# Column hats moved to GpSimd and two PSUM banks to one multiplication

## The diff under test

GpSimd makes the hats of the first three groups as min(d, 1) - 1, which is the hat with opposite sign, between its other work; ScalarE keeps the last group. The contraction weights of those taps are multiplied by -1 once. VectorE multiplies two banks with one instruction and frees both at its end. `PLAN` puts five distance chunks into the first tile of a step and four into the second, where they were four and five. Before the loop VectorE makes all four groups of the first fill.

```diff
-PLAN = ((0, 1, None, 2, 3, None), (4, 5, 6, 7, 8, None))
+PLAN = ((0, 1, 2, 3, 4, None), (5, 6, 7, 8, None, None))
...
+POOL_GROUPS = len(GROUPS) - 1
...
+                def distances_made(fill, k):
+                    pool.wait_ge(s["abs_done"], fill * len(CHUNKS) + (SEED + GROUPS[k][-1] + 1))
+
+                def column_hats(parity, k):
+
+                    c, e = CHUNKS[GROUPS[k][0]][0], sum(CHUNKS[GROUPS[k][-1]])
+                    hat = hat_fill(parity)[:, c:e]
+                    nc.gpsimd.tensor_scalar(hat, hat, 1.0, 1.0, ALU.min, ALU.subtract).then_inc(s["hat_done"], 1)
...
                             row_begin(tile, fill0 + step + 1)
+                            distances_made(fill0 + step + 1, 0)
                             half_sum(used0 + step * 12 + 4 + K)
+                            column_hats(1 - u, 0)
+                            distances_made(fill0 + step + 1, 1)
                             row_end(tile, 1 - u, fill0 + step + 1, used0 + step * 12 + 4)
+                            column_hats(1 - u, 1)
+                            distances_made(fill0 + step + 1, 2)
                             half_sum(used0 + step * 12 + 4 + (HALVES + 1) * K)
+                            column_hats(1 - u, 2)
...
                             absolute(1 - u, nfill, used, (0, 1))
                             row_absolute(nfill)
-                            column_hat(1 - u, nfill, GROUPS[0])
                             values(event0 + step * STEP)
                             absolute(1 - u, nfill, used, (2, 3))
                             row_hat(nfill)
                             absolute(1 - u, nfill, used, (4,))
-                            column_hat(1 - u, nfill, GROUPS[1])
                             absolute(1 - u, nfill, used, (5, 6))
-                            column_hat(1 - u, nfill, GROUPS[2])
...
+                link(nc.vector.tensor_scalar(WT0[:, 0:2, :], WT0[:, 0:2, :], -1.0, None, ALU.mult))
...
-                    for half in range(HALVES):
-                        for ky in range(K):
-                            k = half * K + ky
-                            dve.wait_ge(s["z_ready"], SEED + n0 + k + 1)
-                            z = Z_BANK[(t * 6 + k) % 4][:, 0:BANK_COLS]
...
-                            ins.then_inc(s["z_free"], 1)
+                    for k in range(0, HALVES * K, 2):
+                        dve.wait_ge(s["z_ready"], SEED + n0 + k + 2)
+                        bank = (t * 6 + k) % 4
+                        nc.vector.tensor_tensor(
+                            prod[:, k * BANK_COLS:(k + 2) * BANK_COLS].rearrange("p (k m r w) -> p k m r w", k=2, m=nb, w=w),
+                            PBZ[:, bank:bank + 2, 0:BANK_COLS].rearrange("p k (m r w) -> p k m r w", m=nb, w=w),
+                            rowh[:, k * nb * w:(k + 2) * nb * w].rearrange("p (k m w) -> p k m w", k=2, m=nb
+                                                                           ).unsqueeze(3).to_broadcast([P, 2, nb, CG, w]),
+                            ALU.mult).then_inc(s["z_free"], 2)
...
-                                            pe.wait_ge(s["hat_done"], SEED + (nfill - 1) * len(GROUPS) + NEEDS[k])
+                                            if NEEDS[k] <= POOL_GROUPS:
+                                                pe.wait_ge(s["hat_done"], SEED + (nfill - 1) * POOL_GROUPS + NEEDS[k])
+                                            else:
+                                                pe.wait_ge(s["hat_last"], SEED + nfill)
```

More of the change, by code:

```diff
@@ L221, in build @@
         TMASK = sb("TMASK", [P, 1])
-        PB = [ctx.enter_context(nc.psum_tensor(f"PB{n}", [P, 512], f32)) for n in range(8)]
+        PBD = [ctx.enter_context(nc.psum_tensor(f"PB{n}", [P, 512], f32)) for n in range(2)]
+        PBZ = ctx.enter_context(nc.psum_tensor("PBZ", [P, 4, 512], f32))
+        PBT = [ctx.enter_context(nc.psum_tensor(f"PB{n}", [P, 512], f32)) for n in range(6, 8)]
+        PB = PBD + [PBZ[:, n, :] for n in range(4)] + PBT
         D_BANK, Z_BANK, T_BANK, W_BANK = PB[0:2], PB[2:6], PB[6], PB[7]
@@ L244, in build @@
         conv2_mm = sem("conv2_mm")
+        hat_begun = sem("hat_begun")
         stored = sem("stored")
@@ L249, in build @@
                   "far_ready", "far_t", "flag_ready", "flag_b", "rel_ready", "d_ready",
-                  "abs_done", "hat_begun", "hat_done", "row_sub", "row_abs", "row_hat", "row_ready", "z_free", "z_ready",
+                  "abs_done", "hat_done", "hat_last", "row_sub", "row_abs", "row_hat", "row_ready", "z_free", "z_ready",
                   "half_sum", "val_ready", "t_ready", "vt_done", "w_ready", "y_done", "y_zero", "res_mm", "x_done", "x_added")
@@ L255, in build @@
                    "y_done", "half_added", "half_done", "rest_added", "win_added", "x_done")
-        SEEDED0 = ("abs_done", "hat_done", "row_ready", "z_ready", "val_ready", "t_ready", "vt_done", "w_ready", "y_done")
+        SEEDED0 = ("abs_done", "hat_done", "hat_last", "row_ready", "z_ready", "val_ready", "t_ready", "vt_done", "w_ready", "y_done")
         SEEDED_R = ("px_turned", "abs_done", "hat_done", "z_ready", "sum_ready", "y_done", "half_added", "win_added")
@@ L501, in column_hat @@
                 nc.scalar.activation(hat[:, c:e], hat[:, c:e], ACT.Relu, bias=PONE, scale=-1.0
-                                     ).then_inc(S0["hat_done"], 1)
+                                     ).then_inc(S0["hat_last"], 1)
             def row_absolute(fill, part=slice(0, STEP)):
@@ L528, in sample @@
                     event0 = act.snap(v * (TILES + 1))
-                    absolute(0, fill0, done0, range(4))
-                    column_hat(0, fill0, GROUPS[0])
-                    absolute(0, fill0, done0, (4, 5))
+                    act.wait_ge(S0["hat_done"], fill0 * POOL_GROUPS + SEED)
+                    absolute(0, fill0, done0, range(6))
                     row_absolute(fill0, slice(0, 1))
@@ L538, in sample @@
                     row_hat(fill0, slice(1, 2))
-                    act.wait_ge(S0["hat_done"], SEED + fill0 * len(GROUPS) + len(GROUPS) - 1)
-                    column_hat(0, fill0, GROUPS[-1])
                     with act.Fori(0, STEPS // 2) as i:
@@ L754, in tile_step @@
                     dve.wait_ge(s["val_ready"], SEED + tiles * HALVES)
-                    for half in range(HALVES):
-                        for ky in range(K):
-                            k = half * K + ky
-                            dve.wait_ge(s["z_ready"], SEED + n0 + k + 1)
-                            z = Z_BANK[(t * 6 + k) % 4][:, 0:BANK_COLS]
[L760 to L767, removed]
-                            ins.then_inc(s["z_free"], 1)
+                    rowh = ROWH[:, parity, 0:STEP * NREL * w].rearrange("p (t n) -> p t n", t=STEP)[:, t, :]
+                    prod = PROD[:, :, :].rearrange("p h n -> p (h n)")
+                    for k in range(0, HALVES * K, 2):
[7 more added lines that the diff above has]
+                            ALU.mult).then_inc(s["z_free"], 2)
                     for half, rows in ((1, w), (0, w // 2)):
@@ L779, in tile_step, with first_hats @@
                             AX.X, ALU.add).then_inc(s["val_ready"], 1)
[L781 to L791, removed]
+                def first_hats(fill, v):
+                    for k, g in enumerate(GROUPS):
+                        hat = HAT[:, CHUNKS[g[0]][0]:sum(CHUNKS[g[-1]])]
+                        dve.wait_ge(s["abs_done"], SEED + fill * len(CHUNKS) + g[-1] + 1)
+                        if k < POOL_GROUPS:
+                            nc.vector.tensor_scalar(hat, hat, 1.0, 1.0, ALU.min, ALU.subtract).then_inc(s["hat_done"], 1)
+                        else:
+                            nc.vector.tensor_scalar(hat, hat, 1.0, -1.0, ALU.min, ALU.mult).then_inc(hat_begun, 1)
+                            dve.wait_ge(hat_begun, v + 1)
+                            nc.vector.tensor_scalar(hat, hat, 1.0, None, ALU.add).then_inc(s["hat_last"], 1)
                 def add_result(event, e, tpar):
@@ L800, in sample @@
                 fills = dve.snap(far * ((NWIN - 1) * (STEPS + 1)) + (STEPS + 1))
-                row_end, hat_end = dve.snap(fills * STEP + SEED), dve.snap(fills * len(GROUPS) + SEED)
+                row_end, hat_end = dve.snap(fills * STEP + SEED), dve.snap(fills * POOL_GROUPS + SEED)
                 with dve.Fori(0, far * (NWIN - 1) + 1) as v:
@@ L806, in sample @@
                     tile0 = dve.snap(v * TILES)
-                    first_hats(fill0, v * len(GROUPS[1:-1]))
+                    first_hats(fill0, v)
                     with dve.Fori(0, B) as b:
@@ L822, in sample @@
                         dve.wait_ge(s["row_ready"], SEED + (fill0 + STEPS + 1) * STEP)
-                        dve.wait_ge(s["hat_done"], SEED + (fill0 + STEPS + 1) * len(GROUPS))
+                        dve.wait_ge(s["hat_done"], SEED + (fill0 + STEPS + 1) * POOL_GROUPS)
```

(2 more changed lines are left out.)

## What the kernel has to compute

```python
v = ((1 - wy) * (1 - wx))[:, :, :, None] * corner(y0, x0) + ((1 - wy) * wx)[:, :, :, None] * corner(y0, x0 + 1) + (wy * (1 - wx))[:, :, :, None] * corner(y0 + 1, x0) + (wy * wx)[:, :, :, None] * corner(y0 + 1, x0 + 1)
...
val = _bilinear(fg, py, px) * mask[:, :, :, None]
wr = dcn_w.reshape(G, CG, CG, K * K)
out = jnp.einsum('bgtchw,goct->bgohw', val, wr) + dcn_b.reshape(1, G, CG, 1, 1)
```

## Where the time went without the edit

| | |
|---|---|
| median of 3 runs | 536.86 us (534.16 to 537.72) |
| profiled execution | 532.73 us, its span 530.9 us |
| TensorE matmul busy | 473.8 us, 89% |
| VectorE busy | 420.2 us, 79% |
| ScalarE busy | 389.7 us, 73% |
| GpSimd busy | 270.8 us, 51% |
| granted TensorE clock, mean | 0.964 of full speed |
| from 90 to 120 us, in the loop of block 1 | TensorE 30.00, VectorE 27.14, ScalarE 28.03, GpSimd 18.60 us busy; clock 1.00 |

### Its profile

The page is one execution under the profiler, slowest core; times in us unless marked ns, Lnnn a source line. Parts: engine busy times, 40 slices in busy tenths (PEclk is TensorE's granted clock), DMA queues, the critical chain, the costliest instruction groups (busy, mean ns, idle before and its releaser), DMA issues.

```text
span 530.9 us, 11373 instructions
## 1 busy us (share of the span) xinstructions
PE 473.8 (89%) x3335; PEld 416.4 (78%) x3335; DVE 420.2 (79%) x670; ACT 389.7 (73%) x523; POOL 270.8 (51%) x188
## 2 busy tenths in 40 slices
PE   1696999999999999999984999999958799999993
PEld 0682999999999999999983457999953346899993
DVE  4897589989899998888995155999993426599997
ACT  4686899999999999999984387877730246787770
POOL 7144666666666666666645400777650000267773
PEclk9997799999999999999995999999997999999998
DMA  4700000000000000000000000000000000000000
GB/s 136 245 3 1 1 2 1 0 0 0 0 0 0 0 0 0 0 0 0 0 0 1 0 0 1 2 0 0 0 1 0 0 1 0 2 1 0 0 1 40
DMA packets 2927, 5.82 MB, mean 11 GB/s; under 512 B 809, under 2 KB 1772, under 8 KB 2906
## 3 DMA queue, kind: packets, MB, share of 16 engines
q1 hardware_dynamic: 2380, 5.07, 3.1%
q10 hardware_dynamic: 528, 0.52, 0.3%
HBM read 4.02 MB, written 0.52 MB: 9 GB/s over the span
## 4 chain that ended last, share of the span: by engine, by line
PE 70%; DVE 11%; issue 8%; POOL 5%; ACT 5%; DVEq 0%; POOLq 0%; ACTq 0%
PE PB L1154 30%; PE PB L1261 14%; PE PB L1138 6%; PE PB L1242 5%; PE PB L1224 5%; PE PB L1169 4%; PE PB L1161 3%; DVE ROWH L974 2%; POOL HAT L461 1%; ACT HAT L633 1%; PE PB L1325 1%; DVE ROWD L914 1%; DVE PROD L974 1%; PE PB L1107 1%; POOL ARENA L329 1%
## 5 line engine op out<-in xcount | busy, mean ns | idle before, releaser
L1154 PE MATMUL PB<-ARENA,HAT 128*128 x1152 | 182.8, 301 | 0.2 <-issue 0.2
L1154 PEld LDWEIGHTS PB<-ARENA,HAT 128*128 128x128 f32 x1152 | 162.7, 191 | 2.9 <-issue 0.7
L764 DVE TENSOR_TENSOR PROD<-PB,ROWH 128x480 f32<-128x480 f32 x192 | 117.6, 653 | 23.0 <-PE PB L1154 19.9
L1261 PE MATMUL PB<-ARENA,HAT 128*128 x1152 | 130.8, 276 | 2.6 <-ACT ARENA L640 2.4
L1261 PEld LDWEIGHTS PB<-ARENA,HAT 128*128 128x128 f32 x1152 | 129.4, 192 | 4.6 <-issue 4.0
L633 ACT ACTIVATE HAT<-ROWH,PCONST 32x1152 f32<-32x1152 f32 x72 | 90.2, 1253 | 10.1 <-PE PB L1261 9.1
L493 ACT ACTIVATE HAT<-PB 128x512 f32<-128x512 f32 x153 | 85.4, 598 | 12.0 <-PE PB L1138 11.4
L387 POOL TENSOR_TENSOR PROD<-PROD 128x720 f32<-128x720 f32 x32 | 53.8, 1683 | 59.8 <-DVE PROD L764 59.8
L501 ACT ACTIVATE HAT<-HAT,PCONST 128x1024 f32<-128x1024 f32 x66 | 82.9, 1256 | 0.5
L776 DVE TENSOR_REDUCE VAL<-PROD 128x144 f32<-128x1440 f32 x64 | 78.8, 1273 | 4.8 <-DVE PROD L764 1.5
L1224 PE MATMUL PB<-XNP,CONVW 128*128 128x512 f32 x108 | 51.6, 636 | 16.9 <-DVE XNP L712 16.9
(11 more groups left out here) (143 smaller groups left out, 526.8 us busy)
## 6 DMA issues: line engine op xcount, KB each, us to landing
CONVW<-in_convw SPq DMA_DIRECT2D x3, 576.0 KB, 5.5
X<-in_x SPq DMA_DIRECT2D x1, 512.0 KB, 4.1
ARENA<-PROD SPq DMA_DIRECT2D x4, 128.0 KB, 2.9
out<-RES SPq DMA_DIRECT2D x1, 512.0 KB, 2.6
ROWD<-in_selb SPq DMA_DIRECT2D x1, 495.0 KB
TOGEN<-in_togen SPq DMA_DIRECT2D x1, 288.0 KB
WR<-in_wr SPq DMA_DIRECT2D x2, 144.0 KB, 5.9
ARENA<-RES ACTq DMA_DIRECT2D x2, 128.0 KB, 3.3
```

What stands on the lines that cost most here:

```text
L764: ins = nc.vector.tensor_tensor(prod.rearrange("p (m r w) -> p m r w", m=nb, w=w), z.rearrange("p (m r w) -> p m r w", m=nb, w=w), rowh.un ...
L1154: ins = nc.tensor.matmul(o, lhs, rhs, start=True, stop=True)
L1261: ins = nc.tensor.matmul(Z_BANK[j * 2 + k][:, (t - a) * R_COLS:(t - a + 1) * R_COLS].rearrange("p (y o) -> p y o", y=R_WIN), HATR[:, parit ...
```

## A guess before measuring

The prediction took block 1's closed TensorE-VectorE ring as the bound: 2 x 0.5 - 0.22, about 0.8 us a step, 12 us over 16 steps, less about 1 us at the start, giving 547.5 us, range 537 to 554.

## On the chip

Change in run time: +26.2%.

The change made the kernel slower: 677.03 us (675.71 to 678.24) against 535.51 us (534.10 to 537.72), ratio 1.2625 with a 95% interval of 1.2594 to 1.2656. The prediction was 547.5 us. The profiled execution after has a span of 675.1 us.

What follows compares the result with a forecast made beforehand.

Steps and rivals of the forecast that it cites:

- VectorE's ring and the pair: Block 1's sampling loop: TensorE and VectorE form a closed 6.90 us ring without slack; two-bank multiplication adds 0.5 us a tile.
- The moved plan: Block 1's loop: one distance chunk leaves from behind the transposes in a step's second tile, saving 0.22 us a step.
- GpSimd's price: Block 1's loop: each GpSimd hat of 1024 elements takes at most 1.9 us, by the row operation's rate.
- GpSimd's fit: Block 1's loop: GpSimd's half sums, row operations and hats make 14.3 us of a 14.6 us step, fitting barely.
- The start of the loop: Start of block 1's loop: about 1 us given back, since ScalarE no longer makes the first hats.
- The way to the other side: Block 1's loop: with more ring slack, TensorE's work sets the pace; shorter start and saved VectorE overhead leave about 533 us.

## Afterwards

### Why the prediction was wrong

**Main cause.** The hats that went to GpSimd cost 3.63 us each where the prediction allowed at most 1.9, and they stand in GpSimd's order between the half sums that VectorE needs and the products that TensorE can make. A step became a ring of 23.1 us: half sum, hat, row product, hat, half sum, hat on GpSimd (16.8 us), then banks 2 and 3 on TensorE and their multiplication (6.3 us). The loop of block 1 went from 219.0 to 360.3 us. With GpSimd's row subtraction halved, which lies outside this ring, the kernel kept 674.59 of 677.03 us; with one operation fewer in each hat the loop fell to 323.0 us. With the two-bank multiplications and the moved plan, but all hats left on ScalarE, the kernel took 591.12 us, so moving the hats added 86 us.

**VectorE's ring and the pair: right.** The prediction said that TensorE runs in a closed ring with VectorE without slack, and that a multiplication of two banks lengthens it by 0.5 us a tile. With the two-bank multiplication alone and the old order of the chunks the kernel took 551.93 us against 537.0, 15 us more, and the tiles were 7.4 us in place of 6.9.

**The moved plan: wrong in sign.** The prediction took 0.22 us off a step, because one distance chunk left the second tile's ring. It priced the chunk and didn't ask what the chunk that moved forward waits for. Chunk 4 in the first tile needs a PSUM bank that ScalarE empties behind the row absolute value, and so behind GpSimd's row subtraction and second half sum. That closed a ring of 17.05 us. With the moved plan beside the pairs the kernel took 591.12 us, with the old plan 551.93: 39 us. In the whole change GpSimd's ring is longer, and chunk 4 waits 0.87 us in one step of its trace, where it waits 1.75 us with the hats on ScalarE; what the plan costs in it was not measured. When the hats were cut to half their columns the ring through the plan became the limit, at 19.6 us a step on average.

**GpSimd's price: wrong.** The hat has one input, and the prediction priced its 1024 elements at the rate of the row subtraction, which reads two, as an upper bound: 1.9 us. It is no bound. The hat took 3.63 us with two operations and 2.77 with one, the row subtraction 2.67 for 1440 elements. The Trainium skill, GPSIMD Engine Reference, section "When to use GPSIMD", advises VectorE for elementwise work and holds GpSimd to be roughly at line rate with one input. The advice agrees with the trace, the rate doesn't: VectorE made three hats of the same shape and operations ahead of the loop, in 0.68, 0.70 and 1.92 us, against GpSimd's 3.63.

**GpSimd's fit: wrong, in price and in method.** The prediction added GpSimd's instructions (14.3 us), compared them with the step (14.6 us) and concluded that they fit, barely; so it put no term for GpSimd into its time. With the measured 3.63 us a hat the same sum is about 19.4 us and doesn't fit: 16 such steps are 310 us, 91 more than the loop before. The ring in the change added about 50 us to that, for the sum says when an engine is full, not how long a ring through it is. With hats of 1.92 us, the assumed price, the loop still took 312.9 us, 94 more than before. The measured times can be put in a row: pairs 552, moved plan on top 591, hats on top 677 us; or hats and moved plan without pairs 628 us, and the pairs on top 49, since with pairs the half sum also waits for bank 3, which stands behind the transposes.

**The start of the loop: too small to matter.** ScalarE was to give back about 1 us by no longer making the first hats; the first copy of values, which marks the start of the loop, came at 60.8 in place of 61.2 us.

**The way to the other side**, 533 us if VectorE's ring had more slack than it seemed, was not there: the pair alone cost its full 0.5 us a tile.

What stays open: the whole change with the old plan was not tried, so the plan's share beside GpSimd's hats isn't known; nor were the hats on GpSimd tried with single banks and the old plan, so what they cost by themselves isn't either.

### What to carry to other kernels

When work moves to an idle engine, draw the order of that engine's queue for one step, with what each instruction waits for and who waits for it, and add up the closed rings; a busy sum under the step's length promises nothing. An instruction that moves forward in an in-order queue brings its waits along: follow these to their end before its own time is counted. Price an instruction by a row of the same kind and number of inputs, and where there is none, give its price a range that can break the conclusion.

### What was not expected of the hardware

Here GpSimd's one-input `tensor_scalar` costs more for each element than its two-input `tensor_tensor`: 1.92 us for 512 and 3.63 us for 1024 elements with two operations make 3.3 ns an element, against 1.9 ns of the row subtraction (2.67 us for 1440). Its time hardly varied (3615 to 3648 ns over 48 hats), whatever the other engines did meanwhile.

TensorE's granted clock from 100 to 400 us was 0.87 of full speed on average, against 1.00 in the loop before. In the ring of 23.1 us, bank 2 took 1.96 us after an idle time of 3.96 us, and an equal bank elsewhere in the same step 0.98. The granted clock was 0.52 from 216.6 to 221.2 us, the way from bank 2 to the end of bank 3, and 1.00 from 202.9 to 205.0: it is near its lower level, 1.2 in place of 2.4 GHz, just where the ring runs over TensorE. That way was 4.6 us (216.60 to 221.19); at the full clock the kernel before took 1.79 us for two banks, 0.53 for the transposes and 0.22 for a distance chunk, about 2.5 us. So some 2 us of a step of 23 go with the lower clock; this is an estimate, no run took it away.
